# Expert stage: next layer's w1 prepared one expert at a time, and the tokens' norm moved from VectorE to ScalarE

## What was changed

- GpSimd's `prepare` is gone. ScalarE multiplies g into w1 for one expert in every second step of the layer before (experts 0 to 2), and for expert 3 in the layer's last step; VectorE splits each of them in the same pair of steps.
- VectorE still takes the moments and writes the negated mean. ScalarE then writes X - mean and, in a second pass, multiplies by the inverse deviation: 4 + 4 operations of 128x128, put ahead of the third expert's gelu (those of the second group of tokens ahead of the second expert's gelu in the first step; the first group's before the steps).
- The one-column matmuls write into the bank of the last expert's result, and TensorE waits for the new bias ahead of the last `second`, no more directly behind them. VectorE adds that bias later in its step. At a layer's start TensorE waits for the first expert's w1 alone, then for the rest.

```diff
...
 
         def run_layers(eng, begin, step):
             def layer(at_layer, following):
-                step(at_layer, 0, 0, None, True)
+                step(at_layer, 0, 0, None, True, None, None)
                 with eng.Fori(0, NG // 2 - 1) as g2:
                     for gp in range(2):
-                        step(at_layer, g2 * 2 + gp + 1, 1 - gp, None, True)
-                step(at_layer, NG - 1, 1, following, following is not None)
+                        make = (following, g2) if following else None
+                        step(at_layer, g2 * 2 + gp + 1, 1 - gp, None, True, make if gp == 0 else None,
+                             make if gp == 1 else None)
+                make = (following, E - 1) if following else None
+                step(at_layer, NG - 1, 1, following, following is not None, make, make)
 
             begin((0, 0, 0))
             layer((0, 0, 0), (1, 0, 1))
...
             slots(0, 0, 0, 0, 0)
             run_blocks(pool, emit)
 
-            def prepare(l, pair, lp):
-
-                pool.wait_ge(f_w[lp], F_LOADS * (pair + 1))
-                if not isinstance(l, int) or l > 0:
-
-                    pool.wait_ge(f_wp, E * l)
-                for e in range(E):
-                    nc.gpsimd.tensor_tensor(w1g[:, e], w1_s[lp][:, e],
-                                            g_s[:, bass.ds(l * E + e, 1)].broadcast_to([P, F]), ALU.mult
-                                            ).then_inc(f_g, 1)
-
-
-
-
             def stage_exp(n):
 
                 pool.wait_ge(f_lg, n + 1 + LG0)
...
                 stage_bias(0, 0, 0)
                 pool.wait_ge(x_in, 16)
 
-            def step(layer, g, gp, new, more):
+            def step(layer, g, gp, new, more, scale, split):
                 n = layer[0] * NG + g
                 if more:
                     rsqrt(rs_f, f_var, f_rs, n + 3)
                     stage_scores(n + 1, 0 if new else g + 1, new[0] if new else layer[0])
-                if new:
-                    prepare(*new)
                 if more:
                     stage_exp(n + 1)
                     stage_bias(n + 1, new[0] if new else layer[0], 1 - gp)
...
             evacuate(NC - 1, BP - 1, 1)
             act.dma_start(b2_s, b2.rearrange("p (l e h) -> p l e h", l=NL, e=E)).then_inc(b2_in, 16)
 
-            def step(layer, g, gp, new, more):
+            def expert(v, e):
+                return v[:, bass.ds(e, 1)].rearrange("p a f -> p (a f)")
+
+            def scale_w1(at_layer, e):
+                l, pair, lp = at_layer
+                act.wait_ge(f_w[lp], F_LOADS * (pair + 1))
+                act.wait_ge(f_wp, E * l)
+                apart(act)
+                nc.scalar.activation(expert(w1g, e), expert(w1_s[lp], e), ACT.Identity,
+                                     scale=g_s[:, bass.ds(l * E + e, 1)]).then_inc(f_g, 1)
+
+            def stage_norm(n, g, gp):
+
+                if held(n):
+                    act.wait_ge(f_xhT, n - 1 + XH0)
+                act.wait_ge(f_neg, n + 1)
+                for s in range(GT):
+                    last = nc.scalar.activation(xhs[:, gp, s], X[:, bass.ds(g * GT + s, 1), :].rearrange("p a h -> p (a h)"),
+                                                ACT.Identity, bias=nm_f[:, s:s + 1])
+                last.then_inc(f_centred, 1)
+                act.wait_ge(f_centred, n + 1)
+                act.wait_ge(f_rs, n + 1)
+                for s in range(GT):
+                    last = nc.scalar.activation(xhs[:, gp, s], xhs[:, gp, s], ACT.Identity, scale=rs_f[:, s:s + 1])
+                last.then_inc(f_xn, 1)
+
+            def step(layer, g, gp, new, more, scale, split):
                 l, pair, lp = layer
                 n = l * NG + g
                 if isinstance(g, int) and g == 0:
                     act.wait_ge(f_bias, l + 1)
                 for e in range(E):
+                    if isinstance(n, int) and n == 0 and e == 1:
+                        stage_norm(1, 1, 1)
+                    if more and e == 2:
+                        stage_norm(n + 2, (g + 2) % NG, gp)
+                    if scale and e == 1:
+                        scale_w1(*scale)
 
                     act.wait_ge(f_y, FY0 + E * n + e - 1)
                     for c in range(GT):
...
                                              bias=bias1[:, lp, e * GT + c:e * GT + c + 1]
                                              ).then_inc(f_gelu, 1)
 
-            run_layers(act, lambda first_layer: None, step)
+            run_layers(act, lambda first_layer: stage_norm(0, 0, 0), step)
 
 
         @block.tensor
...
                     last = nc.tensor.transpose(PS[:, xh_bank(n), s * P:(s + 1) * P], xhs[:, gp, s], ident_s[:])
                 last.then_inc(f_xhT, 1)
 
-            def bias_of_offset(l, pair, lp):
+            def bias_of_offset(l, pair, lp, n):
 
                 pe.wait_ge(f_w[lp], F_LOADS * (pair + 1))
+                pe.wait_ge(f_sum, FS0 + E * n)
                 for ec in range(E * GT):
                     e, c = ec // GT, ec % GT
-                    last = nc.tensor.matmul(PS[:, 5, ec:ec + 1], w1_s[lp][:, e, c * P:(c + 1) * P],
+                    last = nc.tensor.matmul(PS[:, Y_BANK[E - 1], ec:ec + 1], w1_s[lp][:, e, c * P:(c + 1) * P],
                                             lb_s[:, bass.ds(l * E + e, 1)], start=True, stop=True)
                 last.then_inc(f_bp, 1)
-                pe.wait_ge(f_bias, l + 1)
 
             def first(n, lp, gp, e):
 
...
                 pe.wait_ge(f_bias, 1)
                 pe.wait_ge(f_xhTs, 1)
 
-            def step(layer, g, gp, new, more):
+            def step(layer, g, gp, new, more, scale, split):
                 l, pair, lp = layer
                 n = l * NG + g
-                if isinstance(g, int) and g == 0:
-
-                    pe.wait_ge(f_wp, l * E + E)
+                starts = isinstance(g, int) and g == 0
+                if starts:
+                    pe.wait_ge(f_wp, l * E + 1)
                 pe.wait_ge(f_xhTs, n + 1)
                 first(n, lp, gp, 0)
+                if starts:
+                    pe.wait_ge(f_wp, l * E + E)
                 if isinstance(n, int) and n == 0:
                     project(NCH - 1)
                 if new:
-                    bias_of_offset(*new)
+                    bias_of_offset(*new, n)
                 first(n, lp, gp, 1)
                 second(n, lp, 0)
                 if more:
...
                 second(n, lp, 2)
                 if isinstance(n, int) and n == 0:
                     pe.wait_ge(p_link, (NCH - 1) * P_LINKS + 1)
+                if new:
+                    pe.wait_ge(f_bias, new[0] + 1)
                 second(n, lp, 3)
 
             run_layers(pe, begin, step)
...
                     nc.vector.tensor_tensor(w1p[:, lp, 1, e], w1g[:, e], w1p[:, lp, 0, e].bitcast(fp32), ALU.subtract
                                             ).then_inc(f_wp, 1)
 
-            def split_w1(l, lp):
-
-                upper_w1(l, lp)
-                lower_w1(l, lp)
+            def expert(v, e):
+                return v[:, bass.ds(e, 1)].rearrange("p a f -> p (a f)")
+
+            def split_w1(at_layer, e):
+
+                l, pair, lp = at_layer
+                dve.wait_ge(f_g, E * l + e + 1)
+                apart(dve)
+                nc.vector.tensor_copy(expert(w1p[:, lp, 0], e), expert(w1g, e)).then_inc(f_upper, 1)
+                dve.wait_ge(f_upper, E * l + e + 1)
+                apart(dve)
+                nc.vector.tensor_tensor(expert(w1p[:, lp, 1], e), expert(w1g, e),
+                                        expert(w1p[:, lp, 0], e).bitcast(fp32), ALU.subtract).then_inc(f_wp, 1)
 
             dve.wait_ge(scan_done, NB * NQ)
             dve.wait_ge(arg_ready, NQ * NB)
...
             def stage_moments(n, g):
 
                 dve.wait_ge(f_sum, E * n + E)
+                if held(n):
+                    dve.wait_ge(f_xn, n)
                 moments(f_moments, n * 2, lambda s: at(X, g, s), st_f, mv_f, rs_f, GT, f_var)
-
-            def stage_norm(n, g, gp):
-
-                stage_moments(n, g)
-                stage_scale(n, g, gp)
-
-            def stage_scale(n, g, gp):
-
-                if held(n):
-                    dve.wait_ge(f_xhT, n - 1 + XH0)
-                dve.wait_ge(f_rs, n + 1)
-                scaled_apart(lambda s: at(X, g, s), mv_f, rs_f, lambda s: xhs[:, gp, s], GT).then_inc(f_xn, 1)
+                nc.vector.tensor_scalar(nm_f, mv_f[:, :, 0], -1.0, None, ALU.mult).then_inc(f_neg, 1)
 
             def each(v):
                 return v.unsqueeze(2).broadcast_to([P, GT, E])
...
             def add_bias(l, lp, first=False):
                 dve.wait_ge(b1_in, 16)
                 dve.wait_ge(f_bp, l + 1)
-                nc.vector.tensor_tensor(bias1[:, lp], PS[:, 3 if first else 5, 0:E * GT], b1_s[:, bass.ds(l * E * GT, E * GT)],
```

(18 more changed lines are left out.)

## The program it belongs to

```python
def _moe_layer(x, rw, rb, g, b, w1, b1, w2, b2):   # E=4 experts, H=128, F=512, top 2
    logits = jnp.einsum('bsh,he->bse', x, rw) + rb
    probs = jax.nn.softmax(logits, axis=-1)
    vals, idx = jax.lax.top_k(probs, K)
    vals = vals / vals.sum(axis=-1, keepdims=True)
    mu = x.mean(axis=-1, keepdims=True)
    xc = x - mu
    xhat = xc * jax.lax.rsqrt((xc * xc).mean(axis=-1, keepdims=True) + EPS)
    xe = xhat[None] * g[:, None, None, :] + b[:, None, None, :]
    h = jax.nn.gelu(jnp.einsum('ebsh,ehf->ebsf', xe, w1) + b1[:, None, None, :], approximate=False)
    y = jnp.einsum('ebsf,efh->ebsh', h, w2) + b2[:, None, None, :]
    expert_out = x[None] + y
    comb = jnp.einsum('bsk,bske->bse', vals, jax.nn.one_hot(idx, E, dtype=x.dtype))
    return jnp.einsum('bse,ebsh->bsh', comb, expert_out)
x = hidden_states
for l in range(L):                                 # L=4 layers
    x = _moe_layer(x, router_w[l], router_b[l], ln_g[l], ln_b[l], w1[l], b1[l], w2[l], b2[l])
```

## Where the time went without the edit

| | us |
|---|---|
| time before, median of 3 runs (2304.45 to 2312.71) | 2306.93 |
| profiled execution: its time | 2305.76 |
| profiled execution: its span | 2303.9 |
| first step of the first layer, TensorE's first `first` to the next step's | 33.1 |
| six steps in the middle of the second layer | 154.3 |
| last step of layers 1, 2, 3 (with the next layer's preparation) | 45.3, 38.3, 37.6 |
| six steps in the middle of the last layer | 171.4 |
| PE busy, share of the span | 2152.2 (93%) |
| DVE busy | 2023.0 (88%) |
| ACT busy | 1515.3 (66%) |
| POOL busy | 957.7 (42%) |

### One profiled run, no edit

One profiled execution on the slowest core, in us unless ns is written; L12 is line 12 of the kernel. 1 busy time (PEld: TensorE's weight loads), 2 busy tenths in 40 slices (PEclk: granted clock), 3 DMA queues, 4 the chain that ended last, 5 costly groups with the idle time before them and its releaser, 6 DMA issues. The chain is left out here.

```text
span 2303.9 us, 49912 instructions
## 1 busy us (share of the span) xinstructions
PE 2152.2 (93%) x16960; PEld 1272.2 (55%) x16960; DVE 2023.0 (88%) x2878; ACT 1515.3 (66%) x1794; POOL 957.7 (42%) x464
## 2 busy tenths in 40 slices
PE   7887999999999999999999998998999999989987
PEld 3342333333333333333333347987899889989976
DVE  5768999999999999999999997777877877787776
ACT  4767888888888888888888873433344334434432
POOL 3224344443434444344434434444444544444442
PEclk9986999999999999999999999998999999999998
DMA  5886122212222221212222133000100010000000
GB/s 171 242 247 176 40 46 41 45 39 49 42 45 46 41 46 39 45 41 48 44 42 46 41 105 110 1 0 0 38 1 0 2 37 0 0 1 6 5 9 19
DMA packets 354955, 114.91 MB, mean 50 GB/s; under 512 B 283000, under 2 KB 345600, under 8 KB 354624
## 3 DMA queue, kind: packets, MB, share of 16 engines
q1 hardware_dynamic: 350416, 110.92, 19.6%
q10 hardware_dynamic: 4464, 3.02, 0.4%
HBM read 67.98 MB, written 45.88 MB: 49 GB/s over the span
## 5 line engine op out<-in xcount | busy, mean ns | idle before, releaser
L1492 DVE TENSOR_TENSOR_SCAN arena<-behind 128x1040 f32<-128x1040 f32 x512 | 1156.9, 2309 | 7.8 <-ACT behind L971 5.1
L1040 ACT ACTIVATE arena<-PS,arena 128x512 f32<-128x512 f32 x512 | 348.7, 688 | 545.6 <-PE PS L1272 544.7
L961 ACT ACTIVATE behind<-PS 128x1024 f32<-128x1024 f32 x512 | 526.7, 1029 | 133.8 <-DVE arena L1492 101.8
L1175 PE MATMUL PS<-arena 128*32 128x128 f32 x8192 | 566.2, 407 | 0.0
L971 ACT ACTIVATE behind<-PS 128x1024 f32<-128x1024 f32 x512 | 539.1, 1053 | 7.5 <-PE PS L1158 3.8
L1284 PEld LDWEIGHTS PS<-arena 128*128 128x128 f32 x4096 | 472.7, 192 | 8.1
L1284 PE MATMUL PS<-arena 128*128 128x128 f32 x4096 | 473.2, 275 | 0.0
L1272 PE MATMUL PS<-parts_xh,parts_w 128*128 128x512 f32 x1536 | 395.5, 411 | 46.1 <-DVE parts_xh L1654 20.2
L765 POOL COPY behind<-carry 128x64 f32<-128x64 f32 x128 | 209.1, 1633 | 517.1 <-DVE arena L1492 381.9
L1175 PEld LDWEIGHTS PS<-arena 128*32 128x32 f32 x8192 | 234.9, 119 | 287.5 <-issue 210.4
L1158 PE MATMUL PS<-arena 96*128 96x512 bf16 x1024 | 314.4, 389 | 53.5 <-ACT behind L971 39.4
(11 more groups left out here) (126 smaller groups left out, 1392.5 us busy)
## 6 DMA issues: line engine op xcount, KB each, us to landing
dl_d<-arena SPq DMA_DIRECT2D x48, 256.0 KB, 3.0
du_d<-arena SPq DMA_DIRECT2D x48, 256.0 KB, 3.3
arena<-dl_d SPq DMA_DIRECT2D x512, 24.0 KB
arena<-b_d SPq DMA_DIRECT2D x64, 192.0 KB
arena<-du_d SPq DMA_DIRECT2D x512, 24.0 KB
b_d<-arena SPq DMA_DIRECT2D x48, 128.0 KB, 2.8
u_d<-behind SPq DMA_DIRECT2D x8, 512.0 KB, 4.0
sz_d<-arena SPq DMA_DIRECT2D x8, 512.0 KB, 4.7
```

What stands on the lines that cost most here:

```text
L961: nc.scalar.activation(seg(dA[:, half])[:, :, 1:], PS[:, 0:2, :].rearrange("p j (i t) -> p (j i) t", t=TC), ACT.Exp).then_inc(exp_done, 1)
L1040: nc.scalar.activation(hT[:, e % 2, c], PS[:, HIDDEN[(GT * e + c) % 3], :], ACT.Gelu, bias=bias1[:, lp, e * GT + c:e * GT + c + 1]).then_i ...
L1175: last = nc.tensor.matmul(PS[32 * j:32 * j + 32, 4 + kk, 0:DB], cd[:, pair, j, 32 * i:32 * i + 32], seg(hb[kk])[:, :, 1 + 16 * j + i], sta ...
L1492: nc.vector.tensor_tensor_scan(hb[kk][:, q * QD * SEG:(q + 1) * QD * SEG], dA[:, q % 2], dB[:, G_, lo:lo + QD * SEG], 0.0, ALU.mult, ALU.a ...
```

## A guess before measuring

It took TensorE to bound the expert stage inside a layer, VectorE only some stretches. Sum: 2306.9 - 28 - 4 - 17 - 5.5 + 2 + 12, about 2266 us, range 2251 to 2284.

## Timing with the edit

Run time went down by 1.8%.

The kernel after takes 2267.2 us (median of 4 runs, 2264.66 to 2267.22) against 2307.6 us of the kernel before on the same chip. The ratio is 0.9824, 95% interval [0.9809, 0.9839]: 1.8% faster, 40 us. The two profiled spans, 2303.9 and 2262.8 us, differ by 41.1 us.

| stretch | before, us | after, us | difference | predicted |
|---|---|---|---|---|
| to the first step of the expert stage | 1388.27 | 1391.39 | +3.1 | } +12 |
| first step | 33.13 | 41.47 | +8.3 | } |
| six steps of layer 1 | 159.79 | 154.69 | -5.1 | -5.5 |
| last steps of layers 1, 2, 3 | 45.30, 38.30, 37.58 | 29.27, 30.84, 30.85 | -30.2 | -28 |
| the steps behind those | 27.17, 28.19, 27.46 | 25.69, 25.69, 25.72 | -5.7 | -4 |

A forecast was written before the change was run, and what follows sets the result against it.

The forecast's parts named there:

- The boundaries: Last steps of layers 1 to 3: without TensorE's idle 8.43 and 4.30 us, each needs 31.1 us; 28 us saved.
- The norm: VectorE's steps in the last layer: 5.43 us of work and 1.12 us of waiting a step would go.
- The last layer: Six steps take 171.4 us against 154.3 as VectorE falls behind; without the norm TensorE sets the pace, 17 us saved.
- The first layer: Steps of about 26.6 us, VectorE likewise relieved of the norm: 5.5 us saved.
- the steps behind the boundaries: Steps following each layer's last step: 4 us more saved.
- the 1.8 us foreseen for slow matmuls: In each layer's last step, slow matmuls behind the bias matmuls would cost TensorE some 1.8 us.
- The start: First norm behind the last evacuation (4 us), next two ahead of gelus, with slow matmuls: 12 us lost in all.
- Eight ScalarE operations: ScalarE's norm operations, 0.28 us each, need 2.3 us and fit the 4.02 us hole ahead of the third expert's gelu.
- scaling w1: On ScalarE in the expert stage: may delay a gelu slightly, 2 us added in all.
- The feared table loads: Way to slower: ScalarE operations at 0.69 us, two 1.28 us loads a step; some 90 us lost, near 2356; chance 0.04.

The follow-up runs named there:

- w1 and bias part alone: The kernel after with the norm alone given back to VectorE, w1 preparation still spread and bias wait still late: 2316.0 us, ratio 1.0037.
- norm part alone: The kernel before with the norm alone moved to ScalarE, w1 prepared in a layer's last step and bias awaited as before: 2274.4 us, ratio 0.985.

## Afterwards

### Why the prediction was right in its time, and where it was wrong

The time and nearly every stretch came as forecast: 2266 us predicted, 2267.2 measured. The main cause was named wrongly: the prediction took the weight preparation at the layer boundaries for the largest term and the norm for a smaller one. Before the change, VectorE needed 26.6 us a step (its norms began at 1658.56 and 1685.15 us) where TensorE needs 25.7, and 4.3 us of that were no work: in nearly every step one two-input operation of VectorE stood still while GpSimd ran a 4.6 us product of two SBUF operands. That collision made VectorE the late engine, and its end is the main cause of the 40 us. The kernel before with a single added wait, which starts GpSimd's product behind VectorE's norm and the start of the sum, takes 2266.9 us, ratio 0.9825 [0.9809, 0.9841]; the change takes 2267.2. In six steps of the second layer VectorE is busy 119.4 us before, 97.4 with that wait and 92.7 with the change. The change ends the collision in another way: without the norm, VectorE reaches the start of the sum before GpSimd's product begins (1645.49 and 1646.98 us in one step of the second layer; none of the line's 128 operations exceeds 383 ns), and then idles 5.49 us for TensorE while the product runs. That the two totals agree within 1 us is chance in part: the single wait leaves 14.4 us more at the boundaries, and the change loses 11.5 us at the start, which the wait doesn't.

- **The boundaries: taking the w1 preparation and the bias wait out of a layer's last step saves 28 us.** The size was right, 30.2 us, but this is the step that failed. By the prediction's own terms the w1 and bias part was worth 30 us (28 and 4, less 2) and the norm part 10.5 (17 and 5.5, less 12 at the start). The w1 and bias part alone made the kernel slower, 2316.0 us, ratio 1.0037 [1.0024, 1.005]; the norm part alone made it 2274.4 us, ratio 0.985 [0.9829, 0.987]. That the sum came out right is luck to this extent: the norm part alone saved 33.5 us, not 10.5, the w1 part alone lost 8 instead of saving 30, and the two misses cancel. The stops at the boundaries were largely where TensorE waited out VectorE's lag (19.4 of the 30.2 us come with the norm part alone), which grew by 0.9 us in each step in which TensorE never stopped. The prediction said "VectorE bounds only some stretches", and took a stretch with TensorE busy throughout as one that VectorE doesn't touch. With the lag left in place, the stop only moved: the bias matmuls waited 12.99 us for VectorE to empty their bank, and the first boundary step took 47.3 us, not 45.3. Only once VectorE is in time is the w1 part worth something: some 7 us, the difference of 2274.4 and 2267.2, a size that isn't certain, as the intervals of the two ratios overlap slightly. The traces show the saving at the boundaries, 10.9 us (the last two steps of layers 1 to 3 together take 168.0 us, against 178.9 with the norm part alone), of which 1.8 are given back in the nine steps with a scaling of w1.
- **The norm costs VectorE 5.43 us of work and 1.12 us of waiting a step.** The 5.43 was read as work. It is 1.14 us of work and 4.3 us of standing still: over the run one operation of that line takes 346 ns (median) and at most 4689, and a product of GpSimd of 4.6 us lies beside it. With the product held back until the norm was done, the norm took 1.14 us, and the start of the sum behind it 5.44 instead of 1.13: 2302.8 us, ratio 0.9978 [0.9969, 0.9988]. So it isn't the norm as such that pays but the operation with two SBUF inputs that meets the product. The Trainium skill has the rule in "SBUF — State Buffer", section "SBUF: two separate sides": VectorE and GpSimd share a port pair in SBUF under an exclusive lock; a VectorE operation with two SBUF inputs needs it against a GpSimd one that reads SBUF, a VectorE operation in a two-port mode needs it too, and the loser is blocked for the whole instruction. This case agrees: up to 4689 ns for one operation beside a product of 4626 (median), and 1.12 us unchanged for the four with an input in PSUM.
- **The last layer gives 17 us.** It gave 10.9. This term was too large: the six steps before were 170.5 us long and not 171.4, and the lag was taken for the only wait. In the last layer VectorE has the final norm as well, so its moments come late, and ScalarE holds the third gelu back behind them: four steps took 26.5 to 27.3 us instead of 25.7. With the two norm passes ahead of the fourth gelu the layer's steps are 25.7 us throughout.
- **The first layer gives 5.5 us, the steps behind the boundaries 4.** 5.1 and 5.7 were measured. In the boundary steps 12 bias-following matmuls took 2.97, 4.58 and 4.58 us, so the 1.8 us foreseen for slow matmuls at each came as 0, 1.6 and 1.6; the granted clock was 1.00 in the first case (2.4 GHz) and 0.62 in the others, partly at 2.4 and partly at 1.2 GHz, with TensorE busy in all of the 6 us before in the first and the second. What decides between them isn't shown.
- **The start loses 12 us.** It lost 11.5. The first norm behind the last evacuation cost 3.1, the first step 8.3. The reason given, ScalarE's order, which puts gelus behind a norm that waits for VectorE's moments, is borne out: ScalarE waited 8.74 us for the negated mean in the first step and TensorE stood idle 4.52 us behind it. But the order costs in every step in which VectorE is late: with the first three norms back on VectorE the second step began 12 us earlier and the kernel took 2265.9 us, hardly less than 2267.2, as ScalarE then waited 8.27 us for the moments one step later. With the passes ahead of the fourth gelu, 7.2 us of the first step and 5.5 of the last layer came back, 2254.4 us in all, ratio 0.9767 [0.9751, 0.9784].
- **Eight ScalarE operations take 2.3 us and fit the hole of 4.02; scaling w1 costs 2 us.** The eight take 2.6 us and fit. The sizes held. Each of the scaled steps is 0.2 us longer (a row of 24 matmuls takes 5.91 instead of 5.70 us). The feared table loads did not come: ScalarE shows a single one, 1.28 us, in the whole expert stage. That way's price was added up slightly high, too: eight times 0.69 us and two loads of 1.28 make 8.1 us, not 8.3, and its 1.4 us of slack stand in no row that was shown.

What stays open: how much of the 7 us of the w1 part comes from the late bias wait and how much from the split; the two weren't run apart. Nor is it known why 12 matmuls behind the one-column ones took from 2.97 to 5.47 us in different traces, which moves a boundary step by up to 3 us. The kernel with both the single wait on GpSimd and the w1 part was not run.

### What to carry to other kernels

An engine that is busy without a break may still be followed by one that falls behind: compare the starts of the same instruction in two successive steps (here 26.6 us against 25.7), and look for the place where the lag is paid; curing that place alone moves the payment, and can make it dearer. Where an operation's mean is far above its median, look at what the other engines run at the time before moving it: here one wait on GpSimd was worth as much as the whole change, and more than moving the norm to another engine (2266.9 against 2274.4 us). Work given to an engine with a fixed order needs a place where its own inputs are surely there; one gelu further on was worth some 13 us more.

### What the runs showed of the hardware

- A VectorE operation of 128x128 with both inputs in SBUF takes 346 ns, and up to 4689 ns beside a GpSimd product of 4.6 us with two SBUF inputs; with one input in PSUM it takes 342 ns, beside that product too (1.12 us for four; of 512 in the run with the product behind the start of the sum none takes more than 354). GpSimd's product kept its 4.6 us beside either.
- Unexpected was that a cast, which has one input, pays as well: 128x512, float32 to the rounded float32 of TensorE, 434 ns in the kernel after (median). With the w1 part alone nine of the 12 casts start beside GpSimd's 3.61 us product and take 2.63 to 2.65 us each; the three that start as it ends take 0.44 to 0.45. The Trainium skill, "SBUF — State Buffer", section "Who interferes with whom", counts a cast in a two-port mode among the operations that contend with GpSimd for the lock. The trace agrees with that, though it doesn't show the mode.
